# A graph network's bilinear stage: summed index innermost, all products on GpSimd

### What is the reference?

```python
def _L1_gnn_ref(x, edge_index, W_tp, weight, bias):
    row, col = edge_index
    messages = jnp.einsum('eu,ev,uvw->ew', x[row], x[col], W_tp)
    out = jnp.zeros((x.shape[0], 16)).at[row].add(messages)
    return out @ weight.T + bias

x = _layernorm(x + _L0_gnn_ref(...))
x = _layernorm(x + _L1_gnn_ref(...))      # the stage of the change
x = _layernorm(x + _L2_gnn_ref(...))
x = _layernorm(x + _L3_gnn_ref(...))
```

### What does the change do?

The columns of the matrix that makes T are reordered once at the start, so that T comes out with u innermost. GpSimd makes all four products of a pack, each from a ScalarE copy. VectorE no longer multiplies; it only sums, now over neighbouring elements. The bias and norm steps are as before.

```diff
@@ -235,9 +235,8 @@
         gates = [[tile_of(k) for k in ks] for ks in ((3, 7, 8, 9), (1, 2, 4, 14))]
         rh, nn, zx, mT = (tile_of(k) for k in range(10, 14))
         sT = [spare[4][:, 0:P], spare[4][:, P:2 * P]]
-        prod = [spare[5][:, 0:512], spare[5][:, 512:1024]]
-        raw, pool_prod = ([spare[a][:, 0:512], spare[a][:, 512:1024], spare[8][:, 512 * k:512 * (k + 1)]]
-                          for k, a in enumerate((6, 7)))
+        raw = [spare[a][:, 512 * k:512 * (k + 1)] for a in (5, 6) for k in range(2)]
+        pool_prod = [spare[a][:, 512 * k:512 * (k + 1)] for a in (7, 8) for k in range(2)]
 
         ps = [ctx.enter_context(nc.psum_tensor(f"ps{k}", [P, 1024], FP32)) for k in range(4)]
         ysl = [ps[3][:, 512 * b:512 * b + P] for b in range(2)]
@@ -364,9 +363,9 @@
         def multiply(eng, o, products, x_tile, g, k):
 
             s0 = g * PACK + 2 * k
-            return eng.tensor_tensor(o.rearrange("p (s u w) -> p s u w", s=2, u=F),
-                                     products.rearrange("p (s u w) -> p s u w", s=2, u=F),
-                                     x_tile.rearrange("p (k f) -> p k f", f=F)[:, s0:s0 + 2, :].unsqueeze(3)
+            return eng.tensor_tensor(o.rearrange("p (s w u) -> p s w u", s=2, u=F),
+                                     products.rearrange("p (s w u) -> p s w u", s=2, u=F),
+                                     x_tile.rearrange("p (k f) -> p k f", f=F)[:, s0:s0 + 2, :].unsqueeze(2)
                                      .broadcast_to((P, 2, F, F)), ALU.mult)
 
         NODE_PHASES = 5
@@ -635,11 +634,11 @@
                 wait_loaded(pool, 1, i, c)
                 for g in range(PACKS):
                     n = pack_count(i, c, g)
-                    for k in range(1, 4):
+                    for k in range(4):
                         pool.wait_ge(b_read[k], n + 1)
                         if has_packs_before(i, c, g):
                             pool.wait_ge(b_z, 4 * (n - 1) + k + 1)
-                        multiply(pool, pool_prod[k - 1], raw[k - 1], xin[c][:, :], g, k).then_inc(b_pool, 1)
+                        multiply(pool, pool_prod[k], raw[k], xin[c][:, :], g, k).then_inc(b_pool, 1)
 
             sum_by_source(x1_t)
             node_steps(pool, bilinear)
@@ -805,11 +804,11 @@
                     return
                 n = pack_count(i, c, g)
                 copy_turned(i, c + (g + 1) // PACKS, (g + 1) % PACKS)
-                for k in range(1, 4):
+                for k in range(4):
                     act.wait_ge(b_ps, 4 * n + k + 1)
                     if has_packs_before(i, c, g):
-                        act.wait_ge(b_pool, 3 * (n - 1) + k)
-                    act.activation(raw[k - 1], bank_of(k), ACT.Copy).then_inc(b_read[k], 1)
+                        act.wait_ge(b_pool, 4 * (n - 1) + k + 1)
+                    act.activation(raw[k], bank_of(k), ACT.Copy).then_inc(b_read[k], 1)
 
             def bilinear(i, c):
                 for g in range(2, PACKS):
@@ -1207,7 +1206,9 @@
             dve.wait_ge(w_tp, 1)
             for j in range(PACK):
                 o = wbk[j // 4][:, (j % 4) * 256:(j % 4 + 1) * 256]
-                dve.tensor_scalar(o, ps[0][:, 0:256], blk[:, j:j + 1], None, ALU.mult).then_inc(w_made, 1)
+                dve.tensor_scalar(o.rearrange("p (w u) -> p w u", u=F),
+                                  ps[0][:, 0:256].rearrange("p (u w) -> p w u", u=F), blk[:, j:j + 1], None,
+                                  ALU.mult).then_inc(w_made, 1)
             dve.wait_ge(w_bias, WEIGHTS_MADE)
 
             def split(i, c):
@@ -1438,32 +1439,16 @@
             sum_by_source()
 
 
-            def first_pair(i, c, g):
+            def bilinear_pack(i, c, g):
 
                 if not inside(i, c, NODE_TILES):
                     return
                 n = pack_count(i, c, g)
-                if g == 0:
-                    wait_loaded(dve, 1, i, c)
-                dve.wait_ge(b_ps, 4 * n + 1)
-                if has_packs_before(i, c, g, 2):
-                    dve.wait_ge(b_z, 4 * (n - 2) + 1)
-                multiply(dve, prod[n_par(c, g)], bank_of(0), xin[c % 2][:, :], g, 0).then_inc(b_read[0], 1)
-
-            def bilinear_pack(i, c, g):
-
-                if not inside(i, c, NODE_TILES):
-                    return
-                n = pack_count(i, c, g)
-                first_pair(i, c + (g + 1) // PACKS, (g + 1) % PACKS)
                 for k in range(PACK // 2):
-                    if k == 0:
-                        dve.wait_ge(b_read[0], n + 1)
-                    else:
-                        dve.wait_ge(b_pool, 3 * n + k)
+                    dve.wait_ge(b_pool, 4 * n + k + 1)
                     s0 = g * PACK + 2 * k
                     dve.tensor_reduce(slots(zz)[:, s0:s0 + 2, :],
-                                      ([prod[n_par(c, g)]] + pool_prod)[k].rearrange("p (s u w) -> p s w u", s=2, u=F),
+                                      pool_prod[k].rearrange("p (s w u) -> p s w u", s=2, u=F),
                                       AX, ALU.add).then_inc(b_z, 1)
 
             def bilinear(i, c):
@@ -1475,9 +1460,9 @@
                                   prm[:, A_BTP:A_BTP + F].unsqueeze(1).broadcast_to((P, SLOTS, F)),
                                   ALU.add).then_inc(b_zb, 1)
                 dve.wait_ge(b_zb, m + 1)
+                wait_loaded(dve, 1, i, c)
                 dve.tensor_tensor(vv[:, :], zz, xin[c][:, :], ALU.add).then_inc(v_done, 1)
                 norm(1, 1, i, c, vv[:, :], [lambda g=g: bilinear_pack(i, c + 1, g) for g in range(2)])
-            first_pair(0, 0, 0)
             bilinear_pack(0, 0, 0)
             bilinear_pack(0, 0, 1)
             node_steps(dve, bilinear)
```

### Where does the old version spend its time?

How to read it: one execution, slowest core, us unless ns; L and a number is a source line. 1 busy time by engine, 2 the same in 40 slices (tenths; PEclk the granted TensorE clock), 3 DMA queues, 4 the chain that set the end, 5 groups by cost and what they waited for, 6 DMA issues and landing times.

```text
span 6877.5 us, 55576 instructions
## 1 busy us (share of the span) xinstructions
PE 3485.7 (51%) x13227; PEld 2616.9 (38%) x13227; DVE 3666.5 (53%) x5658; ACT 1519.4 (22%) x3562; POOL 3543.8 (52%) x3049
## 2 busy tenths in 40 slices
PE   5888888853555555477710035500035431018776
PEld 2444444433555555465510034400034321018743
DVE  6999999974222222299931046411146660008778
ACT  3555555541000000033300001200001330003223
POOL 3666666644888888755577720077710027760000
PEclk9999999999999999998955556855556655557788
DMA  3111111123222222211100000300000320000022
GB/s 78 31 31 31 31 31 31 31 66 81 24 27 26 25 27 24 26 33 32 35 8 6 6 2 0 110 9 6 6 1 0 91 60 7 6 5 1 1 70 80
DMA packets 399247, 204.97 MB, mean 30 GB/s; under 512 B 139018, under 2 KB 372046, under 8 KB 399138
## 3 DMA queue, kind: packets, MB, share of 16 engines
q1 hardware_dynamic: 267314, 181.00, 9.3%
q0 software_dynamic: 131840, 22.92, 5.9%
HBM read 132.58 MB, written 51.85 MB: 27 GB/s over the span
## 4 chain that ended last, share of the span: by engine, by line
DVE 25%; issue 21%; POOL 16%; another core or an unknown queue 16%; PE 12%; DMA 5%; ACT 2%; DVEq 2%; SPq 1%; POOLq 0%; ACTq 0%
POOL sums_all L610 8%; PE ps L1013 6%; POOL yg L596 4%; DVE arena L1465 4%; DVE arena L1413 3%; DMA sums_all<-cmb,sidx 2%; POOL xg L574 2%; DVE arena L1396 2%; DVE arena L1248 2%; DVE arena L1272 2%; POOL ft_t L563 1%; PE ps L935 1%; PE ps L1000 1%; DMA edge_in<-far_row 1%
## 5 line engine op out<-in xcount | busy, mean ns | idle before, releaser
L1013 PE MATMUL ps<-arena 128*128 128x128 f32 x2976 | 645.9, 402 | 1650.8 <-issue 986.1
L1413 DVE TENSOR_TENSOR arena<-arena,ps 128x128 f32 x1488 | 428.0, 288 | 1699.4 <-remote 976.8
L629 POOL DMA_INDIRECT extra<-x_t,srci x784 | 824.0, 1051 | 876.4 <-issue 876.4
L1013 PEld LDWEIGHTS ps<-arena 128*128 128x128 f32 x2976 | 594.0, 304 | 1693.0 <-issue 1693.0
L973 PE MATMUL ps<-yg,extra 128*128 128x16 f32 x3136 | 678.1, 374 | 707.3 <-DMA yg<-x_t,gidx 707.0
L973 PEld LDWEIGHTS ps<-yg,extra 128*128 128x128 f32 x3136 | 673.1, 332 | 712.4 <-issue 547.7
L935 PE MATMUL ps<-edge_in,wl 17*128 17x512 f32 x784 | 704.4, 1076 | 102.4 <-DMA edge_in<-far_row 100.3
L629 POOL DMA_INDIRECT extra<-h_t,srci x392 | 410.9, 1048 | 596.8 <-issue 596.8
L610 POOL DMA_INDIRECT sums_all<-cmb,sidx x392 | 614.7, 1568 | 123.6 <-issue 118.8
L574 POOL DMA_INDIRECT xg<-in_x,xidx x392 | 448.1, 1143 | 351.0 <-DVE xp L1230 242.1
L563 POOL DMA_INDIRECT ft_t<-fts,fidx x392 | 506.0, 1291 | 139.2 <-issue 118.0
(11 more groups left out here) (185 smaller groups left out, 5928.2 us busy)
## 6 DMA issues: line engine op xcount, KB each, us to landing
edge_in<-far_row SPq DMA_DIRECT2D x98, 256.0 KB
arena<-in_src_row SPq DMA_DIRECT2D x56, 448.0 KB
x_t<-yout SPq DMA_DIRECT2D x42, 448.0 KB, 3.4
xin<-x_t SPq DMA_DIRECT2D x42, 448.0 KB, 4.7
ain<-arena SPq DMA_DIRECT2D x42, 448.0 KB, 5.2
extra<-x_t,srci POOLq DMA_INDIRECT x784
edge_in<-x_t SPq DMA_DIRECT2D x28, 448.0 KB, 4.8
sums_all<-zero SPq DMA_DIRECT2D x44, 144.0 KB
```

Of the source, the lines that this page charges most:

```text
L629: pool.indirect_dma_start(dy[:, t, :], None, table, bass.IndirectOffsetOnAxis(ap=srci[:, t:t + 1], axis=0)).then_inc(d_gathered[n % QUEUE] ...
L1013: last = pe.matmul(ps[2][:, j * P:(j + 1) * P], oneh[b][:, j * P:(j + 1) * P], placed[b][:, j * P:(j + 1) * P], start=True, stop=True)
L1413: dve.tensor_tensor(o, o, ps[2][:, j * P:(j + 1) * P], ALU.add).then_inc(acc_done, 1)
```

### How long did it take before?

| | before |
|---|---|
| median of 3 runs | 6879.14 us (6878.31 to 6879.95) |
| the profiled execution | 6879.44 us, its span 6877.5 us |
| busy over the span | PE 3485.7 us, DVE 3666.5, POOL 3543.8, ACT 1519.4 |
| mean granted TensorE clock | 0.799 |

### What happened to the run time?

The edit hardly moved the run time (+0.47%).

The changed kernel takes 6910.43 us (median of 8 runs, 6905.69 to 6914.04) against 6878.72 us for the kernel before on the same chip. The ratio is 1.0047, 95% interval 1.0036 to 1.0058: 31.7 us slower. The profiled execution took 6915.66 us.

The account below looks back on a forecast made before the run. GpSimd was to bound the bilinear stage: 29.6 us of products plus 3.5 to 4.5 us idle, put at 33.5 to 34.5 us per tile against 39, 14 times, 65 to 77 us less: 6810 us, range 6785 to 6845.

Parts of the forecast that it names:

- GpSimd is the bound of the changed stage: Bilinear stage: four GpSimd products of 1.06 us, 4.23 us per pack, 29.6 us per tile, become the bound.
- a dearer product: GpSimd's product with x repeated over the middle index: at 1.35 us, 37.8 us per tile plus 3.6 idle, kernel about 6913 us.
- The gap between tiles: GpSimd can do only pack 0 during VectorE's between-tile steps, so about 3.5 to 4.5 us per tile stay idle.
- the right chain: Between tiles: VectorE's bias, residual, row sum and centring, 5.2 to 5.8 us, then ScalarE squares for 0.95 us, copies pack 1.
- VectorE's sum over neighbouring elements: Bilinear stage: a sum of 512 contiguous elements should take some 0.65 us where the strided one took 1.02 us.
- the gain at about 40 us: Bilinear stage: if sums kept their 1.02 us, VectorE would still save its product, about 40 us in all.
- TensorE was named as close to the bound: Bilinear stage: TensorE, 4.03 us busy per pack by its matmuls and a transpose more, is about as close as GpSimd.

### Why was the prediction wrong?

**The main cause.** I forecast 6810 us, 69 us less, and the kernel took 6910.43 us, 31.7 us more. GpSimd is the bound of the changed stage, as forecast, but its product costs 1.226 us from one start to the next and not the 1.06 us that I took from the products of before. In those, x was repeated over the innermost index; the new order repeats it over the middle one. With that one pattern put back, and the rest of the changed kernel untouched, the pace went from 1.226 to 1.016 us per product and the kernel from 1.0047 to 0.9935 of the time before (6836 us, inside my range of 6785 to 6845): about 77 us of 6880, in line with 392 products x 0.21 us = 82 us. This is the step that failed: I priced a changed instruction by its old record because it does the same arithmetic on as many elements.

The prediction named a dearer product as the strongest way to a slower kernel, at 1.35 us and 6913 us, and gave slower a chance of 0.06. That chance was far too small, since no row had a product with the new pattern. That the kernel came out at 6910 us, close to 6913, is luck: 1.226 us per product with the idle time I had forecast would make 28 x 1.226 + 3.6 = 37.9 us per tile, still less than the 39.3 us of before. It took the second error, below, to make the change a loss. With either error taken away alone the kernel was faster than before: 0.9935 of its time with the cheap product, and just faster, 0.9986 (0.9977 to 0.9996), with the short gap.

The Trainium skill puts a two-input elementwise instruction on GpSimd at about 2.6 cycles per element because both operands come through one read port (GPSIMD Engine Reference, section 3.1). For 512 elements at the 1.2 GHz of that page's section 1 that is an estimate of 1.11 us. Here plain operands took 1.23 us from start to start, above that estimate, and the innermost repeat 1.016 us, below it; the measurement decides.

**The gap between tiles.** I expected GpSimd to idle 3.5 to 4.5 us per tile, between the products of the next tile's first pack and those of its second. It idles 6.24 us, and one product per tile is held up by 0.9 us besides. I had named the right chain (bias, residual, row sum, centring, square, copy of the second pack) but let the bias add take 1.2 us as before. It now takes 5.09 us: it starts in the middle of GpSimd's run over the four products of the next tile's first pack and ends 1 us after that run. With the sums written to PSUM, so that the add has one SBUF operand, it took 1.10 us beside the same run of products, the gap fell to 2.76 us and the kernel to 0.9986 of the time before, some 42 us less than the changed kernel. So the overlap was the second step that failed: the add's old duration came from a kernel in which GpSimd paused for VectorE's sums.

The Trainium skill says that VectorE with two SBUF inputs and GpSimd reading SBUF exclude each other for a whole instruction, and that a reduce never contends (SBUF — State Buffer, section "Who interferes with whom"). The traces agree on both: the add with two SBUF operands waited, with one it did not, and the sums stayed at 0.69 us beside the products. That the add is kept out over four products and not one is more than the section says.

**The sum, corrected.** 28 x 1.226 + 0.9 + 6.24 = 41.5 us per tile, which is the measured 41.47 us, against 39.3 us before. I had 33.5 to 34.5 us, itself a slip, since my own terms (29.6 us of products and 3.5 to 4.5 us idle) add up to 33.1 to 34.1 us. Of the 7.9 us missing from the middle of that, 28 x (1.226 - 1.058) = 4.7 us are the product, and the gap with the held-up product, 7.1 us where I had 4, is the rest. With x repeated over the innermost index and the sums in PSUM, both at once, a tile took 32.3 us and the kernel 84 us less than before. That kernel computes other values and can't be used, but it shows that the forecast of 69 us failed by these two prices and not by the structure of the sum.

**What was right.** VectorE was the bound before and isn't now. VectorE's sum over neighbouring elements was put at 0.65 us and measured 0.68. I put the gain at about 40 us if the sums kept their old 1.02 us; with the old index order and all products on GpSimd it was 32 us, with the product at its old price too. TensorE was named as close to the bound; it kept up at a pack per 4.2 us (29.33 us for seven) in the kernel with the cheap product and the sums in PSUM.

**Why two good halves make a loss.** The index order alone, with VectorE still making the first product, took 0.9892 of the time before (72 us less). It takes load off VectorE, the bound, and makes GpSimd dearer only where it had slack. All four products on GpSimd in the old order took 0.9950 (32 us less): VectorE loses its product, and GpSimd's stay at 1.02 us. Together VectorE is relieved twice, and spends 182 us waiting, while GpSimd gets a third more products, each a fifth dearer.

**What stays open.** Why the bias add is kept out until the run of products ends, while another VectorE step with the same conflict (the final scaling, 2.1 to 2.25 us instead of 1.09) gets in after one product, wasn't told apart. It isn't the add as such. In the kernel before, the same add began 0.8 us into a product, took 1.19 us, and it was the next product that waited:

```profile
3099.00 2.08 POOL L367 TENSOR_TENSOR extra<-arena,xin 128x512 f32<-128x512 f32 x2 [1.25 <-DVE arena L1465]
3101.04 1.91 POOL L367 TENSOR_TENSOR extra<-extra,xin 128x512 f32<-128x512 f32 x1
```

And with the new index order but VectorE still making the first product, it was kept out in twelve tiles and got in after one product in the thirteenth. So a step that meets a busy GpSimd can cost anything from its own time to the whole run.

### What carries over to other kernels?

When an index order is changed to suit one engine, the operands of every other engine that touches the data change too: price each by a row with the new pattern, and where no row has it, give the bound engine's term a range instead of a point. On GpSimd a product with one operand repeated over the innermost index was a sixth cheaper here than with that operand read element by element, while VectorE's product took the same time either way. A duration from a kernel in which the other engine had pauses doesn't hold once that engine runs through. Where VectorE must run beside a busy GpSimd, one operand in PSUM can take it out of the conflict. And once one step has taken the load off the bound, a second one that also makes another engine dearer can turn the gain into a loss: here each half of the change alone beat the kernel before, and the whole did not.

### What did the runs show of the hardware?

- A GpSimd product of 128 x 512 float32 from SBUF took 1.016 us per instruction with one operand repeated over the innermost 16, and 1.23 us with it repeated over the middle index or not at all. The same change of pattern left VectorE's product (one operand in PSUM) at 0.68 us.
- A VectorE sum over 16 elements of 128 x 512 took 0.68 us over neighbours and 1.02 us at a stride of 16 elements; back to back one started every 0.59 us (four in 2.46 us) and every 0.94 us.
- A VectorE add of two SBUF operands (1.09 us at its shortest) took 5.09 us when it began in GpSimd's run over a pack's four products, 4.26 us with four faster ones and 3.87 us with three, but 1.43 us in one tile of that last kernel and 1.19 us in the kernel before; with one operand in PSUM it took 1.10 us beside the run of four.
